# A two-layer attention and expert kernel: loop of tiles rebuilt as an unrolled pipeline with batches

### What does this kernel compute?

```python
x = x + sigmoid(q @ k.T / sqrt(32)) @ v                 # attention 0, one head, QK width 32
s = softmax(xn @ gate_w.T); c = s kept for the 2 best of 8
x = x + sum_e c[e] * ((silu(xn @ w1[e] + b1[e]) * (xn @ w3[e] + b3[e])) @ w2[e] + b2[e]) + shared expert
# attention 1: 16 heads of width 8; per head only the 32 best of the 77 keys
scores = Q @ K.T / sqrt(8); top = top_k(scores, 32); x = x + (softmax(top) @ V[top]) @ Wo.T + bo
# experts 1: 2 best of 8 with a capacity (counted over tokens), one shared hidden layer of 256
hidden = silu(xn @ w_gate.T); x = x + sum_e combine[:, e] * (hidden @ w_down[e].T)
```

### Which lines change?

The loops over steps are gone: each engine has one flat list of calls. Attention 0 and the router work on the batches of tiles (0), (1), (2, 3), (4 to 7). For tiles 1 to 7 the first expert layer is computed transposed, inner channels on partitions, in pieces of experts for one or two tiles: its biases become per-partition biases of the activations, and the routing weights arrive as a row written to DRAM and read back by broadcast. Tile 0 keeps the old form with fp32 bias rows. The layer norms of attention 0 and of the router are normalised on VectorE. Scores, their maxima and the output tile have two buffers; the block-diagonal keys have 32 rows per group; the hidden layer of experts 1 is produced transposed. The two warm-ups of eight products after the first are gone, as are the three in the tail. The last group of weights is taken in halves, and the last tile's outputs are weighed and summed on VectorE. Early, bias, row, w3 and late transfers are issued on the ACT queue.

The order of calls of the two longest lists is cut. Lines in the form `+` are new and `-` old.

```diff
+BATCHES = [(0,), (1,), (2, 3), (4, 5, 6, 7)]
+PIECES = ([(1, 1, (0, 1, 2, 3)), (1, 1, (4, 5, 6, 7)), (1, 1, (8,))]
+          + [(t, 2, experts) for t in (2, 4, 6) for experts in ((0, 1), (2, 3), (4, 5), (6, 7), (8,))])
-        sw = [sb(f"scores{g}", [P, 2, GK]) for g in range(GROUPS)]
+        sw = [[sb(f"scores{n}{g}", [P, 2, GK]) for g in range(GROUPS)] for n in range(2)]
-            for i in range(-2, FIRST):
-                start(i)
-            with eng.Fori(FIRST, LAST + 1) as i:
-                body(i)
-            for i in range(LAST + 1, TILES + 2):
-                finish(i)
         # transfers: SP
-            sp.dma_start(early[:], early_d).then_inc(early_in, 16)
-            sp.dma_start(rows[:], rows_d.partition_broadcast(128)).then_inc(rows_in, 16)
-            sp.dma_start(late[:], late_d).then_inc(late_in, 16)
-            sp.dma_start(w3[:], w3_d).then_inc(w13_in, 16)
+            def spread_combine(n):
...
+                sp.wait_ge(c0T_act, n + 1)
+                sp.dma_start(c0_dram[:, cols], c0T[0:E, ts, :].rearrange("e t p -> e (t p)")).then_inc(c0_out, 16)
+                sp.wait_ge(c0_out, 16 * n)
+                sp.dma_start(cb[:, :, cols.start - P:cols.stop - P], c0_dram[:, cols].partition_broadcast(128)).then_inc(cb_in, 16)
         # transfers: ACT
+            act.dma_start(early[:], early_d).then_inc(early_in, 16)
+            act.dma_start(brow[:], brow_d).then_inc(brow_in, 16)
+            act.dma_start(rows[:], rows_d.partition_broadcast(128)).then_inc(rows_in, 16)
+            act.dma_start(w3[:], w3_d).then_inc(w13_in, 16)
+            act.dma_start(late[:], late_d).then_inc(late_in, 16)
         # TensorE
-                nc.tensor.matmul(R0[:], ones3[:], bias3[:, cols], start=True, stop=False)
-                nc.tensor.matmul(R0[:], xT[1][:], w1[:, cols], start=False, stop=True).then_inc(h1_mm, 1)
+            def piece_h1(n):
...
+                for j, n_e in enumerate(experts):
+                    w = w1[:, n_e * INTER:(n_e + 1) * INTER] if n_e < E else sw13[:, 0:INTER]
+                    last = nc.tensor.matmul(R0[:, j * k * P:(j + 1) * k * P], w, rhs, start=True, stop=True)
+                last.then_inc(h1_mm, 1)
-                bank = (R0, R1)[g % 2]
+                bank = (pS, W1)[g % 2] if t == 0 else pS
...
+                part = slice(g * QK, (g + 1) * QK)
+                nc.tensor.matmul(bank[:, 0:GK], qT1[part, :], kbd[part, t // PER_BATCH].rearrange("p h k -> p (h k)"),
+                                 start=True, stop=True).then_inc(s_mm, 1)
-                    last = nc.tensor.transpose(R1[:, 256 + n * 128:384 + n * 128], hid[:, n * 128:(n + 1) * 128],
-                                               ident)
+                    last = nc.tensor.matmul(pS[:, k * P:(k + 1) * P], l("wg")[:, k * 128:(k + 1) * 128], xT[1][:],
+                                            start=True, stop=True)
         # VectorE
+            def normalise(k, t):
+                dve.wait_ge(ln_rstd[k], (min(t, 2) + 1, BATCH_OF[t] + 1, t + 1, t + 1)[k])
+                nc.vector.tensor_scalar(xn0[:, t, :] if k < 2 else xn[k - 2][:], x[:, t, :], lnmv[:, k, t, 0:1],
+                                        lnrs[:, k, t:t + 1], ALU.subtract,
+                                        ALU.mult).then_inc(ln_done[k] if k < 2 else (ln_first, ln_last)[k - 2], 1)
+            values0()
+            stats(0, 0)
+            moments(0, 0)
+            normalise(0, 0)
...
+            best(0, 0, 5)
+            normalise(1, 2)
+            best(0, 5, 7)
...
         # ScalarE
+            def piece_act(n):
...
+                for j, n_e in enumerate(experts):
+                    cols = slice(j * k * P, (j + 1) * k * P)
+                    last = nc.scalar.activation(ha[n % 2][:, cols], R0[:, cols], ACT.Silu, bias=e("bias")[:, n_e:n_e + 1])
+                last.then_inc(h1_act, 1)
         # GpSimd
+            def piece_weigh(n):
...
+                nc.gpsimd.tensor_tensor(part, part, cb[:, experts[0]:experts[-1] + 1, (t0 - 1) * P:(t0 - 1 + k) * P],
+                                        ALU.mult).then_inc(weighed, 1)
+            def piece_gate(n):
...
+                nc.gpsimd.tensor_tensor(gT[:, experts[0]:experts[-1] + 1, (t0 - 1) * P:(t0 - 1 + k) * P],
+                                        ha[n % 2][:, 0:used].rearrange("p (e c) -> p e c", e=len(experts)),
+                                        hl[n % 2][:, 0:used].rearrange("p (e c) -> p e c", e=len(experts)),
+                                        ALU.mult).then_inc(gated, 1)
```

More of the change, by code:

```diff
@@ L124, in build @@
[L124 to L133, removed]
@@ L188, in build @@
[L188 to L196, removed]
+        early_in, late_in, x0_in, x_in, rows_in, brow_in = (
+            sem(n) for n in ("early_in", "late_in", "x0_in", "x_in", "rows_in", "brow_in"))
@@ L302, in _, with keys0 @@
[L302 to L306 removed]
+                for _ in range(8):
+                    nc.tensor.matmul(pY[:], warm[:, 0:128], warm[:], start=True, stop=True)
+            def keys0():
+                pe.wait_ge(early_in, 16)
+                nc.tensor.matmul(pD[0:QK, 0:B * KEYS], e("wk0"), ctxT, start=True, stop=True).then_inc(k0_mm, 1)
@@ new lines, in moe0_out @@
+            def moe0_out(t):
+                pe.wait_ge(q1_act, t)
+                pe.wait_ge(c0T_act, BATCH_OF[t] + 1)
+                pe.wait_ge(gated, PIECES_UNTIL[t])
+                nc.tensor.matmul(pY[:, 0:D], c0T[:, t, :], b2[:], start=True, stop=False)
+                for n in range(E + 1):
+                    w = w2[:, n * D:(n + 1) * D] if n < E else sw2[:]
+                    last = nc.tensor.matmul(pY[:, 0:D], gT[:, n, (t - 1) * P:t * P], w, start=False, stop=(n == E))
+                last.then_inc(y0_mm, 1)
@@ L703, in _, with turn3, route1, hidden @@
-            iterations(pe, start, body, finish)
+            def turn3(t):
+                pe.wait_ge(ln_done[3] if t < LAST else ln_last, t + 1 if t < LAST else 1)
+                nc.tensor.transpose(pD[:, 256:384], xn[1][:], ident).then_inc(xT_mm[3], 1)
+            def route1(t):
+                pe.wait_ge(xT_in[3], t + 1)
+                nc.tensor.matmul(logits1, xT[1][:], l("router"), start=True, stop=True).then_inc(r1_mm, 1)
+            def hidden(t):
+                pe.wait_ge(xT_in[3], t + 1)
+                pe.wait_ge(s_act, GROUPS * min(t + 3, TILES))
+                if t + 2 >= TILES:
+                    pe.wait_ge(ya_act, t)
+                for k in range(2):
+                    last = nc.tensor.matmul(pS[:, k * P:(k + 1) * P], l("wg")[:, k * 128:(k + 1) * 128], xT[1][:],
+                                            start=True, stop=True)
+                last.then_inc(hid_mm, 1)
@@ new lines, in moe1_b @@
+            def moe1_b(t):
+                pe.wait_ge(wd_in, 16)
+                pe.wait_ge(hid_act, t + 1)
+                if t < LAST:
+                    pe.wait_ge(tg_set, t + 1)
+                for k in range(2):
+                    last = nc.tensor.matmul((pD if t < LAST else R0)[:], hidT[:, k, :], wd[:, k, 512:], start=(k == 0),
+                                            stop=(k == 1))
+                last.then_inc(yb_mm, 1)
+            warm_up_first()
+            first_bias(3)
@@ new lines, in _ @@
+            first_h(2)
+            turn_c0(0)
+            first_h(3)
+            turn_c0(1)
+            first_h(4)
+            first_turn(0)
+            turn0(2)
+            first_turn(1)
+            first_turn(2)
+            moe0_first()
+            attn0_q(2)
+            piece_h1(0)
+            attn0_z(2)
+            turn2(0)
+            queries1(0)
+            attn0_o(2)
+            scores(0, 0)
+            piece_h3(0)
+            scores(1, 0)
+            scores(2, 0)
+            piece_h1(1)
@@ new lines, in _ @@
+            piece_h3(1)
+            turn1(2)
+            piece_h3(2)
+            piece_h1(2)
+            route0(2)
+            piece_h1(3)
+            moe0_out(1)
+            piece_h3(3)
+            scores(3, 0)
+            turn_c0(2)
+            turn0(3)
+            attn0_q(3)
+            piece_h1(4)
+            piece_h3(4)
+            attn0_z(3)
+            turn2(1)
+            turn_weights(0, 0)
+            piece_h3(5)
+            turn_weights(1, 0)
+            attn0_o(3)
@@ new lines, in _ @@
+            queries1(1)
+            piece_h1(5)
+            scores(0, 1)
+            scores(1, 1)
+            scores(2, 1)
+            piece_h1(6)
+            weigh_values(0, 0)
+            piece_h3(6)
+            piece_h3(7)
+            piece_h1(7)
+            turn1(3)
+            scores(3, 1)
+            route0(3)
+            moe0_out(2)
+            turn_weights(2, 0)
+            piece_h3(8)
+            turn_weights(3, 0)
+            weigh_values(1, 0)
+            weigh_values(2, 0)
@@ new lines, in _ @@
+            weigh_values(3, 0)
+            piece_h3(9)
+            turn_c0(3)
+            turn_cx(0)
```

(387 more changed lines are left out.)

2390 lines of the change are left out of this document (1105 added, 1285 removed).

### Where does the old version spend its time?

One profiled execution on the slowest core, in us unless ns is written; L12 is line 12 of the kernel. 1 busy time (PEld: TensorE's weight loads), 2 busy tenths in 40 slices (PEclk: granted clock), 3 DMA queues, 4 the chain that ended last, 5 costly groups with the idle time before them and its releaser, 6 DMA issues.

```text
span 279.4 us, 5834 instructions
## 1 busy us (share of the span) xinstructions
PE 245.4 (88%) x1125; PEld 158.3 (57%) x1127; DVE 213.2 (76%) x1743; ACT 184.6 (66%) x523; POOL 149.5 (54%) x361
## 2 busy tenths in 40 slices
PE   7697769789989999899999999999999896489972
PEld 2335423565876586338865595569656665259531
DVE  1323389799999999992678999898999999990203
ACT  2164273958947878737728887888678775668273
POOL 2254424456464737763275847783768544456170
PEclk9999995979878999857579999997999998595697
DMA  6660000000000000000000000000000000000000
GB/s 161 232 235 0 0 4 1 2 0 1 2 1 0 4 1 0 5 9 0 2 0 2 9 0 0 0 9 0 0 1 9 5 0 2 9 1 12 0 9 9
DMA packets 3953, 5.18 MB, mean 19 GB/s; under 512 B 716, under 2 KB 3157, under 8 KB 3800
## 3 DMA queue, kind: packets, MB, share of 16 engines
q1 hardware_dynamic: 3928, 4.92, 5.8%
HBM read 4.38 MB, written 0.54 MB: 18 GB/s over the span
## 4 chain that ended last, share of the span: by engine, by line
PE 47%; DVE 34%; ACT 8%; POOL 4%; issue 4%; DMA 1%; DVEq 0%; ACTq 0%; SPq 0%; POOLq 0%
DVE scores L801 17%; DVE topr L797 9%; PE pB L427 6%; PE pO L487 6%; PE R L445 5%; PE R L356 4%; PE R L373 4%; DVE top L797 3%; PE R L466 3%; PE W L476 3%; PE R L406 2%; PE R L379 2%; ACT L1156 1%; PE R L355 1%; POOL lnrs L1433 1%
## 5 line engine op out<-in xcount | busy, mean ns | idle before, releaser
L801 DVE MATCH_REPLACE8 scores<-topr,scores 128x77 f32<-128x77 f32 x384 | 83.0, 225 | 0.0
L797 DVE MAX8 topr<-scores 128x8 f32<-128x77 f32 x384 | 71.2, 227 | 0.1
L1223 ACT ACTIVATE ex<-scores,peak 128x154 f32<-128x154 f32 x128 | 43.2, 415 | 6.9 <-POOL peak L1505 4.3
L487 PEld LDWEIGHTS pO<-v,pT 77*128 77x128 f32 x256 | 34.8, 211 | 2.5 <-issue 2.0
L445 PE MATMUL R<-wd,hidT 128*128 128x512 f32 x64 | 34.9, 674 | 1.2 <-ACT hidT L1189 1.2
L487 PE MATMUL pO<-v,pT 77*128 77x9 f32 (+1 forms) x256 | 34.2, 262 | 0.8 <-ACT pT L1232 0.8
L1514 POOL TENSOR_TENSOR pw<-ex 128x308 f32<-128x308 f32 x32 | 26.6, 834 | 11.6 <-ACT ex L1223 11.4
L801 DVE MATCH_VALUE_LOAD scores<-topr,scores 128x8 f32 x384 | 30.0, 78 | 0.0
L801 DVE MATCH_REPLACE8 scores<-top,scores 128x77 f32<-128x77 f32 x128 | 27.6, 225 | 0.0
L797 DVE MAX8 top<-scores 128x8 f32<-128x77 f32 x128 | 23.6, 226 | 4.4 <-ACT scores L1212 3.5
L1495 POOL TENSOR_TENSOR g<-lin,act 128x512 f32<-128x512 f32 (+1 forms) x21 | 20.8, 997 | 9.6 <-ACT lin L1167 9.5
(11 more groups left out here) (148 smaller groups left out, 454.6 us busy)
## 6 DMA issues: line engine op xcount, KB each, us to landing
w<-w_dram SPq DMA_DIRECT2D x3, 512.0 KB, 6.8
wd<-wd_dram SPq DMA_DIRECT2D x1, 1024.0 KB, 6.7
late<-late_dram SPq DMA_DIRECT2D x1, 534.0 KB, 6.0
out_dram<-xo SPq DMA_DIRECT2D x8, 64.0 KB, 1.5
x<-x_dram SPq DMA_DIRECT2D x1, 448.0 KB, 8.2
early<-early_dram SPq DMA_DIRECT2D x1, 266.0 KB, 3.0
rows<-rows_dram SPq DMA_DIRECT2D x1, 192.0 KB, 4.9
shared_w<-sw_dram SPq DMA_DIRECT2D x1, 128.0 KB, 7.6
```

The costliest lines, as they stand in the source:

```text
L487: last = nc.tensor.matmul(pv_out[:, g * HG + h, :], pT[g % 2][:, h * P:(h + 1) * P], v1[:, t // PER_BATCH, g * HG + h, :], start=True, sto ...
L797: nc.vector.max((topr if r else top1)[:, h, :], sw[g][:, 1 if r else 0, cols]).then_inc(step, 1)
L801: nc.vector.match_replace(sw[g][:, 1, cols], in_to_replace=(topr if r else top1)[:, h, :], in_values=sw[g][:, 1 if r else 0, cols], imm_va ...
L1223: last = nc.scalar.activation(ex[g % 2][:, :, cols], sw[g][:, :, cols], ACT.Exp, bias=peak[:, g * HG + h:g * HG + h + 1])
```

### How fast was the old version?

| | before |
|---|---|
| median of 3 runs, us | 278.28 (276.7 to 281.59) |
| span of the profiled execution, us (its own time is not listed apart from the span) | 279.4 |
| busy: PE / PEld / DVE / ACT / POOL, us | 245.4 / 158.3 / 213.2 / 184.6 / 149.5 |
| share of the chain that ended last: PE / DVE / ACT / POOL | 47% / 34% / 8% / 4% |
| instructions | 5834 |

### Faster or slower?

New time over old: 1.124, so slower.

The kernel became slower: 311.65 us (310.46 to 316.71) against 277.49 us, ratio 1.124 with a 95% interval of 1.114 to 1.134. A span is some 1.8 us shorter than the time, and the profiled execution of the kernel before (span 279.4 us) was longer than its median.

What follows compares the result with a forecast made beforehand. The prediction took VectorE's search for the 32 best of 77 keys, about 178 us untouched by the change, as the bound. Lead-in 31 + search stretch 206 + tail 20 = 257 us, put at 256, range 246 to 269.

Steps and rivals of the forecast that it cites:

- relief there should remove most waits: Search stretch: less work for TensorE (busy 198.9 of 217 us) and ScalarE (157) should remove most of VectorE's waits.
- 178 + 22 + 6 idle = 206 us: Search stretch: 178 us of VectorE search, 22 of small work, 6 idle; 206 us, 11 less than before.
- The lead-in: Stretch before the search: 31 us, 3 less; 2.95 us of warm-up products go, the chain stays nearly as long.
- The bias load ahead of the first layer norm: Lead-in: the first layer norm now waits behind a bias load; no separate size given.
- The tail: Stretch after the last search: 20 us instead of 28, from starting the last weights at half a group and skipping the hidden transpose.
- the previous tile's expert outputs: Tail: these take 3.38 us ahead of the last projection; most of 3.21 + 3.38 us was to leave the path.
- The way to the other side: Strongest way to end not faster: VectorE idles 18 us more, tail stays 28 us, 295 us; chance of slower 0.04.
- the one score bank and GpSimd: Search stretch: in-order queues, one score bank after tile 0 and more POOL multiplications double VectorE's idle time; stretch 236 us.

Runs made afterwards that it cites:

- two edits of it: Kernel before without its 40 first-expert-layer bias products, 276.26 us (ratio 1.001); kernel before with 20 of 32 score products on 32 rows, 289.25 us (1.034).

### Why was the prediction wrong?

The prediction was 256 us, 20 us less than before; the kernel took 311.65 us, 34 more.

**The main cause is TensorE's clock.** In the search stretch TensorE ran at half clock for 106 us (40 us before), and 26.5 of VectorE's 42.4 idle us lie there. The largest part of it that was found is the score products, which the change put on 32 rows of the array in place of 128. With the 128 rows put back alone the kernel took 294.76 us, two fifths (by the ratios) to half of the loss less, at a clock of 0.83 in place of 0.74 in the search stretch; and 20 of the 32 score calls on 32 rows, alone in the kernel before, slowed it by 3.4% (2.0 to 4.7%). The number of rows in these calls is all that the edited kernel changes. That the clock carries much of the time is shown by added work too: four unused products at each of 88 places made the kernel 14 us faster (297.45 us), at 0.88 in place of 0.74 in that stretch. Both together, 128 rows and unused products, took 286.88 us, so some 25 of the 34 us came back with the clock.

**The step that failed** is "relief there should remove most waits", with its term "178 + 22 + 6 idle = 206 us" for the search stretch. It measured 241.9 us: 199.5 us of VectorE's work, as predicted, and 42.4 idle. The relief was real, 150 us of TensorE's work in full-clock time for 174, but the estimate kept the clock of the kernel before and put nothing for its falling. The page before showed 0.87 in the stretch, with slices of 0.5 and 0.7 in it; it was read as given, not as something the change moves.

On the clock the Trainium skill says, on the page "TensorE: Matmul & The Clock Gate", under "What's actually happening": "the default state is throttled, and activity releases the throttle." The trace agrees in this: with unused products added the search stretch ran at 0.88 in place of 0.74. It does not agree everywhere: in the last section below the clock falls while TensorE is busy with products of one row.

The same page of the Trainium skill, under "Why this matters for your kernels", says that a single product on 32 rows takes the same time as one on 128. The call of two score products at full clock agrees: 0.75 us on 32 rows in the kernel after and 0.76 us on 128 in the kernel before.

```profile
70.39 0.75 PE L452 MATMUL pS<-kbd,qT 32*128 32x308 f32 x2 [0.61 <-ACT scores L1370]
```

```profile
34.22 0.76 PE L466 MATMUL R<-kbd,qT 128*128 128x308 f32 x2
```

**The lead-in** was put at 31 us, 3 less than before, and measured 39.7. The chain from tile 0's transposition to the search did get shorter, by 2.4 us (28.0 to 25.6), but that transposition came 8.0 us later. The bias load ahead of the first layer norm was named, but given no price, and the fp32 bias products of tile 0 were missed. VectorE's first statistics and TensorE's transposition in the kernel before:

```profile
2.56 0.29 DVE L751 BATCH_NORM_STATS2 lnst<-x 128x6 f32<-128x128 f32 x1 [1.21 <-DMA x<-x_dram]
```

```profile
6.13 0.42 PE L316 MATMUL pA<-early,xn 128*128 128x128 f32 x1
```

In the kernel after, VectorE in order of time, and the chain of waits (L361 are the bias products, L302 is the transposition):

```profile
8.74 0.42 DVE L823 TENSOR_TENSOR v<-pO,rows 77x256 f32<-77x256 f32 x1 [7.26 <-DMA rows<-rows_dram]
9.08 0.28 DVE L846 BATCH_NORM_STATS2 lnst<-x 128x6 f32<-128x128 f32 x1
...
10.60 0.35 DVE L854 TENSOR_SCALAR xn<-x,lnmv,lnrs 128x128 f32<-128x128 f32 x1 [1.02 <-POOL lnrs L1673]
```

```profile
4.77 2.00 PE W L361 x2
...
7.83 2.00 PE W L361 x2
...
10.49 3.71 PE R L361 x4
14.20 0.40 PE pS L302
14.60 1.15 PE pO L361 x2
```

The first statistics start at 9.08 us, for in VectorE's queue they stand behind the adding of attention 0's value bias, which waits for the load of the bias rows. The normalised tile was ready at 10.95 us, but was transposed only at 14.1, behind 7.7 us of bias products at half clock. Without the bias products it was transposed at 11.66 us, and the search started at 36.4 us, 3.3 earlier. Nearly the same came from the clock alone: in the two kernels with unused products at 88 places, which begin in the same way, the first bias products happened to run at full clock (a pair 1.12 us in place of 2.00), tile 0 was transposed at 11.14 and 11.16 us, and the search started at 37.3 and 36.8. So of the 8.0 us some 5 are the load, and the bias products cost the other 3 only where they ran at half clock; both are estimates from these starts. The kernel before varies as well: two edits of it had lead-ins of 36.9 and 38.0 us for 34.1. Nor did the shorter lead-in help: the kernel after without its bias products took 315.69 us, as its search stretch grew to 247.8 us.

**The tail** was put at 20 us and measured 27.1, since the previous tile's expert outputs, forecast to be mostly off the path, stood on it with both halves and ran at half clock. The chain of the kernel after:

```profile
285.33 3.75 PE pD L539 x4
...
292.97 3.43 PE pS L530 x4
```

With the unused products, with 32 rows or 128, the tail took 23.1 us at a clock of 0.94.

**The way to the other side** that the prediction named (VectorE idle twice as long as before, 36 us, and 295 us in all) came near the idle time (42.4 us), but put it down to the one score bank and GpSimd, with the lead-in as forecast. GpSimd got less busy (136.4 us for 149.5). The score bank does make TensorE wait, 5.4 us for the copies of the scores in the kernel after; with the 128 rows put back that wait was 7.6 us and the kernel 16.9 us faster, so it is not what separates these two.

**What stays open.** With 128 rows and unused products the kernel took 286.88 us (277.24 us before): its search stretch nearly all at full clock, and still not faster. In the profile that is the lead-in and some 4 us of search. The order has a part too: in the search time at half clock VectorE idled 25% in the kernel after, and also with the 128 rows put back, but 11% in the kernel before, and 12% there with 32-row products. So the new order makes time at half clock dearer; which of its waits does it is not shown, as none was tried by itself. A second bank for the scores was not tried.

### What carries over to other kernels?

A tuned kernel's granted clock belongs to its balance: before counting time saved on TensorE, look at what ran before the slices in which the clock had fallen, and price the stretch at half clock as well. A product on fewer rows took no less time by itself here, and such products cost 3 to 5% of the kernel's time through the clock; keep full-height operands with zeros in them until a run shows that they can go. When TensorE has fewer instructions and more busy time, compare the same instruction's duration in both traces first: that separates the clock from the work.

### What did the runs show of the hardware?

Work added to TensorE made the kernel faster: 352 products, 14 us less. It has a price: with products at 131 places in place of 88 the kernel took 302.47 us for 297.45, at a higher clock (0.90 for 0.875). And busy time is not the same as a higher clock: with 128 rows in place of 32 in the score products TensorE was busy 184 us for 211 in the search stretch, and its clock was 0.83 for 0.74.

The clock fell while TensorE was busy. The kernel with two unused products at each of 88 places has the same first steps as the kernel after (the first unused product comes later). Its busy time by stage, and TensorE in order of time:

```profile
5.00:10.00 5.00, 5.00 (x13) 1.95 (x13) 0.81 (x3) 0.00 (x0) 0.54 (x2) 0.85 0.91 321
10.00:15.00 5.00, 4.87 (x12) 1.55 (x10) 1.47 (x6) 1.45 (x5) 1.02 (x4) 0.50 0.39 154
```

```profile
6.51 1.12 PE L365 MATMUL W<-brow,ones 1*128 1x512 f32 x2
...
7.94 3.27 PE L365 MATMUL R<-brow,ones 1*128 1x512 f32 x4
```

TensorE had 5.00 of 5 us of work, most of it the bias products of one row; a pair of them took 1.12 us, the next four 3.27 us, and from 10 us on the clock reads 0.50. With the score products (32 rows in place of 128: 0.74 in place of 0.83 in the search stretch) that makes two cases here in which work on few rows went with a lower clock.

In the profile of the kernel after the pairs took 2.00 us from the start and the column reads 1.00 all the same. Its products kept half pace until some 25 us, though TensorE was busy for all of the 12 us from 4 to 16: at 25.26 us the first four products of tile 0's experts took 3.01 us and the next two 1.02 us. So early in a span the durations are to be trusted rather than that column.
